# Routed expert stages: gather buffers, one-hot pairs, expert table and output weighing rearranged

## What was changed

Eight gather buffers take the place of four. The second half of the one-hot pairs, in_tile times the column number, is no longer made by GpSimd: ACT makes it for the first two of four parts (32 small activations with a constant scale), DVE for the other two. DVE computes the table of expert offsets behind the row numbers instead of ahead of them. ACT multiplies the loaded outputs by the share, both choices in the first routed stage and one of two in the last stage, so that DVE adds 128x512 at a time.

```diff
     TILES = (2 * B * T + E * (P - 1)) // P
     PAIRS = 2 * N
     PART = PAIRS // 4
-    AHEAD, HELD = 4, 4
+    BY_ACT = 2
+    AHEAD, HELD = 8, 4
     LOADS = 4
+    WEIGHED = (0,) if final else (1, 0)
     assert TILES <= P and TILES % LOADS == 0
     GATE, UP, DOWN, ROW = 0, hidden, 2 * hidden, 2 * hidden + CHUNKS * C
              "xn_ready", "norm_turned", "norm_taken")
     S = {n: core.sem(n) for n in names}
     gathered = [core.sem(f"gathered_{i}") for i in range(AHEAD)]
...
             nc.gpsimd.memset(mask[:, N, :], 0.0).then_inc(S["counted"], 1)
             nc.gpsimd.memset(hid[:, :, hidden:WIDE], 0.0).then_inc(S["padded"], 1)
-            pool.wait_ge(S["constants"], 3)
-            for part in range(4):
-                mine = slice(part * PART, (part + 1) * PART)
-                pool.wait_ge(S["tiles_marked"], part + 1)
-                nc.gpsimd.tensor_tensor(put[:, mine, 1, :], in_tile[:, mine, :],
-                                        steps16[:, mine].unsqueeze(2).to_broadcast([P, PART, TILES]), ALU.mult).then_inc(S["pairs_put"], 1)
             def gather(t):
                 if t >= AHEAD:
                     pool.wait_ge(S["turned"], t - AHEAD + 1)
...
                 if m % PART == 0:
                     pe.wait_ge(S["places_marked"], m // PART + 1)
                     pe.wait_ge(S["tokens_put"], m // PART + 1)
-                    pe.wait_ge(S["pairs_put"], m // PART + 1)
+                    if m // PART < BY_ACT:
+                        pe.wait_ge(S["pairs_put"], m // PART + 1)
+                    else:
+                        pe.wait_ge(S["pairs_by_dve"], m // PART + 1 - BY_ACT)
                 last = nc.tensor.matmul(ids, at_place[:, m, :], put[:, m, :, :], start=(m == 0), stop=(m == PAIRS - 1))
             last.then_inc(S["ids_full"], 1)
...
                 mine = slice(part * PART, (part + 1) * PART)
                 act.wait_ge(S["tiles_marked"], part + 1)
                 nc.scalar.activation(put[:, mine, 0, :], in_tile[:, mine, :], ACT.Copy, scale=number[:, 0:1]).then_inc(S["tokens_put"], 1)
+                if part < BY_ACT:
+                    for m in range(part * PART, (part + 1) * PART):
+                        last = nc.scalar.activation(put[:, m, 1, :], in_tile[:, m, :], ACT.Copy, scale=float(m))
+                    last.then_inc(S["pairs_put"], 1)
             def take(t):
                 act.wait_ge(S["down_full"], t + 1)
...
                     nc.scalar.copy(hid_T[:, (t - 1) % 2, :], hid_bank[:, (t - 1) % 2, 0:WIDE]).then_inc(S["hid_taken"], 1)
                 if t >= 2:
                     take(t - 2)
-            if not final:
-                for b in range(B):
-                    act.wait_ge(S["norm_turned"], b + 1)
-                    nc.scalar.copy(core.xT[:, b * T:(b + 1) * T], turn_bank[:, :]).then_inc(S["norm_taken"], 1)
+            def weigh(b):
+                act.wait_ge(y_loaded[b], 32)
+                for k in WEIGHED:
+                    for n in range(b * TB, (b + 1) * TB):
+                        last = nc.scalar.activation(y_all[:, k, n, :], y_all[:, k, n, :], ACT.Copy, scale=share[:, k, n:n + 1])
+                    last.then_inc(S["weighed"], 1)
+            for b in range(B + 2):
+                if b < B:
+                    weigh(b)
+                if not final and b >= 2:
+                    act.wait_ge(S["norm_turned"], b - 1)
+                    nc.scalar.copy(core.xT[:, (b - 2) * T:(b - 1) * T], turn_bank[:, :]).then_inc(S["norm_taken"], 1)
         @block.vector
         def _(dve):
...
                 nc.vector.tensor_tensor(at_place[:, mine, :], steps16[:, :].unsqueeze(1).to_broadcast([P, PART, P]),
                                         place16[:, mine].unsqueeze(2).to_broadcast([P, PART, P]), ALU.is_equal)\
                   .then_inc(S["places_marked"], 1)
-            step(nc.vector.tensor_tensor(reached[:, :, :], tile_at[:, :].unsqueeze(2).to_broadcast([P, TILES, E - 1]),
-                                         begin[:, 1:E].unsqueeze(1).to_broadcast([P, TILES, E - 1]), ALU.is_ge))
-            step(nc.vector.tensor_reduce(chosen_by[:, :], reached[:, :, :], AX_X, ALU.add))
-            nc.vector.tensor_scalar(choice[:, :], chosen_by[:, :], float(ROW), None, ALU.mult).then_inc(S["experts_ready"], 1)
+                if part >= BY_ACT:
+                    dve.wait_ge(S["tiles_marked"], part + 1)
+                    nc.vector.tensor_tensor(put[:, mine, 1, :], in_tile[:, mine, :],
+                                            steps16[:, mine].unsqueeze(2).to_broadcast([P, PART, TILES]), ALU.mult).then_inc(S["pairs_by_dve"], 1)
             dve.wait_ge(S["ids_full"], 1)
             step(nc.vector.tensor_scalar(late[:, :], ids[:, 1, :], float(N), None, ALU.is_ge))
...
             step(nc.vector.tensor_tensor(token[:, :], token[:, :], spare_row[:, :], ALU.subtract))
             step(nc.vector.tensor_tensor(token[:, :], token[:, :], held[:, :], ALU.mult))
             nc.vector.tensor_tensor(write_row[:, :], token[:, :], spare_row[:, :], ALU.add).then_inc(S["ids_ready"], 1)
+            step(nc.vector.tensor_tensor(reached[:, :, :], tile_at[:, :].unsqueeze(2).to_broadcast([P, TILES, E - 1]),
+                                         begin[:, 1:E].unsqueeze(1).to_broadcast([P, TILES, E - 1]), ALU.is_ge))
+            step(nc.vector.tensor_reduce(chosen_by[:, :], reached[:, :, :], AX_X, ALU.add))
+            nc.vector.tensor_scalar(choice[:, :], chosen_by[:, :], float(ROW), None, ALU.mult).then_inc(S["experts_ready"], 1)
             for t in range(TILES + 1):
                 if t < TILES:
...
             for b in range(B):
                 dve.wait_ge(y_loaded[b], 32)
-                for k in range(2):
-                    for j in range(TB):
-                        n = b * TB + j
-                        last = nc.vector.scalar_tensor_tensor(core.x[:, n, :], y_all[:, k, n, :], share[:, k, n:n + 1], core.x[:, n, :],
-                                                              ALU.mult, ALU.add)
+                mine = slice(b * TB, (b + 1) * TB)
+                for at, k in enumerate((1, 0)):
+                    if k in WEIGHED:
+                        dve.wait_ge(S["weighed"], len(WEIGHED) * b + WEIGHED.index(k) + 1)
+                        last = nc.vector.tensor_tensor(core.x[:, mine, :], y_all[:, k, mine, :], core.x[:, mine, :], ALU.add)
+                    else:
+                        for n in range(b * TB, (b + 1) * TB):
+                            last = nc.vector.scalar_tensor_tensor(core.x[:, n, :], y_all[:, k, n, :], share[:, k, n:n + 1], core.x[:, n, :],
+                                                                  ALU.mult, ALU.add)
                     last.then_inc(S["added"], 1)
-                    dve.wait_ge(S["added"], 2 * b + k + 1)
+                    dve.wait_ge(S["added"], 2 * b + at + 1)
                 if not final:
                     if b > 0:
                         apply(b - 1)
```

More of the change, by code:

```diff
@@ L1289, in stage_routed @@
     names = ("router_loaded", "weights_loaded", "padded", "counted", "constants", "logits_full", "chosen", "diff_ready", "exp_ready",
-             "ranks_full", "experts_ready", "tiles_marked", "places_marked", "tokens_put", "pairs_put", "ids_full", "ids_ready",
-             "turned", "taken", "up_full", "silu_done", "hidden_done", "hid_turned", "hid_taken", "down_full", "y_ready", "added", "var_ready", "rstd_ready",
+             "ranks_full", "experts_ready", "tiles_marked", "places_marked", "tokens_put", "pairs_put", "pairs_by_dve", "ids_full", "ids_ready",
+             "turned", "taken", "up_full", "silu_done", "hidden_done", "hid_turned", "hid_taken", "down_full", "y_ready", "weighed", "added", "var_ready", "rstd_ready",
              "xn_ready", "norm_turned", "norm_taken")
```

## The program it belongs to

```python
def _L1_ffn_ref(x, Wr, Wg, Wu, Wd):          # x = x + this(_layernorm(x)), twice
    logits = jnp.einsum('bsh,he->bse', x, Wr)
    probs = jax.nn.softmax(logits, axis=-1)
    topk_w, topk_idx = jax.lax.top_k(probs, 2)
    topk_w = topk_w / jnp.sum(topk_w, axis=-1, keepdims=True)
    ...
    gate = jax.nn.silu(jnp.einsum('th,ehi->tei', xf, Wg))
    hidden = gate * jnp.einsum('th,ehi->tei', xf, Wu)
    out = jnp.einsum('tei,eih,te->th', hidden, Wd, cw)
```

## Where the time went without the edit

| | |
|---|---|
| median of the runs | 4407.77 us |
| the profiled execution's own time, its span | 4411.97 us, 4410.2 us |
| first routed stage: first gather issued to first load of `y_all` issued | 3237.86 to 3464.91 us |
| second routed stage, the same | 4145.05 to 4376.62 us |
| starts of two successive turns early in the second stage's loop | 4156.41 and 4158.70 us |
| last group of 16 one-hot matmuls in the second stage | 4140.18 us, lasting 2.08 |

### Profiler output for the unedited kernel

How to read it: one execution, slowest core, us unless ns; L and a number is a source line. 1 busy time by engine, 2 the same in 40 slices (tenths; PEclk the granted TensorE clock), 3 DMA queues, 4 the chain that set the end, 5 groups by cost and what they waited for, 6 DMA issues and landing times. The chain is left out here.

```text
span 4410.2 us, 71551 instructions
## 1 busy us (share of the span) xinstructions
PE 3563.4 (81%) x22546; PEld 2159.9 (49%) x22546; DVE 3017.5 (68%) x5767; ACT 2380.8 (54%) x4446; POOL 1838.1 (42%) x1734
## 2 busy tenths in 40 slices
PE   3888876799999999999997768989768568888585
PEld 1444455466666666666665623333445322322453
DVE  3666646799998989899996746666342467776423
ACT  1433420699999999999994012323223245555232
POOL 2222101577777666677762032323056410110364
PEclk9988987999999999999997879999879779999698
DMA  2221111111111111111111021212101221210212
GB/s 58 47 49 38 33 49 33 22 26 24 25 24 25 24 25 24 22 27 25 26 22 48 15 72 35 61 34 58 49 26 44 69 54 42 51 39 15 62 43 86
DMA packets 142916, 171.59 MB, mean 39 GB/s; under 512 B 21016, under 2 KB 104156, under 8 KB 142560
## 3 DMA queue, kind: packets, MB, share of 16 engines
q1 hardware_dynamic: 131056, 144.09, 13.7%
q0 software_dynamic: 9216, 18.89, 1.5%
q10 hardware_dynamic: 2304, 4.20, 0.3%
HBM read 86.89 MB, written 36.18 MB: 28 GB/s over the span
## 5 line engine op out<-in xcount | busy, mean ns | idle before, releaser
L796 ACT ACTIVATE probs<-score_bank 128x1024 f32<-128x1024 f32 (+1 forms) x576 | 563.0, 978 | 827.5 <-PE score_bank L673 825.3
L935 DVE TENSOR_REDUCE maxima<-max_bank 128x2 f32<-128x1024 f32 (+2 forms) x576 | 667.6, 1161 | 413.6 <-PE max_bank L633 412.9
L2290 POOL TENSOR_TENSOR g<-knorm,e_tab 128x512 f32<-128x512 f32 (+3 forms) x512 | 450.7, 912 | 372.1 <-ACT knorm L2128 354.5
L688 PE MATMUL out_bank<-probs,v 128*32 128x256 f32 (+2 forms) x4352 | 429.4, 410 | 0.9 <-ACT probs L796 0.6
L673 PE MATMUL score_bank<-q,k 64*128 64x512 bf16 (+4 forms) x1536 | 316.3, 373 | 121.3 <-DVE maxima L935 55.5
L1828 PE MATMUL proj_bank<-xT,pack 128*128 128x512 f32 x768 | 386.6, 613 | 21.4 <-issue 11.4
L633 PE MATMUL max_bank<-k,q 62*128 62x512 bf16 (+5 forms) x1536 | 323.1, 379 | 43.6 <-DMA q<-v_scratch 20.7
L127 POOL TENSOR_TENSOR rstd<-var_eps,minus_half 128x4 f32<-128x4 f32 x64 | 65.0, 1015 | 687.0 <-DVE var_eps L122 686.9
L1874 PE MATMUL y_bank<-v,pT 128*128 128x128 f32 x2560 | 322.6, 284 | 29.1 <-ACT scaled L2159 29.1
L1874 PEld LDWEIGHTS y_bank<-v,pT 128*128 128x128 f32 x2560 | 311.4, 200 | 31.7 <-issue 31.7
L1848 PE MATMUL s_bank<-k,q 128*128 128x512 f32 (+3 forms) x1024 | 299.6, 435 | 4.2 <-POOL q L2272 2.6
(11 more groups left out here) (275 smaller groups left out, 8223.5 us busy)
## 6 DMA issues: line engine op xcount, KB each, us to landing
swapped<-crossed SPq DMA_DIRECT2D x256, 128.0 KB, 2.3
q<-g_scratch SPq DMA_DIRECT2D x96, 128.0 KB, 2.9
xcur<-xT SPq DMA_DIRECT2D x40, 256.0 KB, 2.3
y_all<-expert_rows SPq DMA_DIRECT2D x32, 256.0 KB, 5.3
a_scratch<-parts SPq DMA_DIRECT2D x16, 384.0 KB, 2.5
k<-a_scratch SPq DMA_DIRECT2D x96, 64.0 KB
q<-a_scratch SPq DMA_DIRECT2D x96, 64.0 KB
g_scratch<-parts SPq DMA_DIRECT2D x16, 384.0 KB, 2.5
```

Of the source, the lines that this page charges most:

```text
L688: last = nc.tensor.matmul(out_bank[ST * r:ST * (r + 1), g % OP, low:high], v[:, place, j, cfg.khead(g * HG + r), :], probs[:, where, r % 2 ...
L796: nc.scalar.activation(probs[:, (g * NS + o) % SLOTS, :, 0:width], score_bank[:, o % SP_, :, 0:width], ACT.Exp, scale=cfg.scale).then_inc( ...
L935: nc.vector.tensor_reduce(out, found, AX_X, ALU.max).then_inc(max_free, 1)
L2290: last = nc.gpsimd.tensor_tensor(part(g[:, m % 2], i), knorm[:, 0:WIDTH[i]], part(e_tab[:, parity(m)], i), ALU.mult)
```

## Timing with the edit

The edit saved 2.3% of the run time.

The changed kernel takes 4312.8 us, the median of four runs from 4300.5 to 4329.7. The kernel before took 4411.1 us beside it, four runs from 4405.2 to 4424.9. The ratio is 0.9767, with a 95% interval from 0.9741 to 0.9792: 98 us less, where 100 were forecast.

The account below looks back on a forecast made before the run. The prediction took gathers queued behind unready scatters to bound the tile loops, then GpSimd's issue, with VectorE pacing the routing. Savings of 79 + 10 + 7 + 4.5 = 100 us from 4407.77 gave 4307 us, range 4294 to 4330.

Parts of the forecast that it names:

- The loop: Tile loops of both routed stages: eight buffers leave GpSimd's issue, 2.55 us a tile, as bound; 190 us each, 79 us saved.
- a limit on outstanding gathers: Rival for the tile loops: the number of gathers outstanding counts; with the scatter later, loops of 227 and 231 us, 4398 us.
- filling and draining: Ends of each tile loop: added to 72 x 2.55 us to give the estimated 190 us.
- The routing: One-hot parts before each tile loop: without GpSimd, VectorE needs about 3.5 us a part, not 5.4; 10 us saved together.
- The expert table behind the row numbers: Between routing and tile loop: the moved table hides under the first gather's landing.
- The weighing: After each tile loop: ACT weighs, VectorE does two additions of some 1.2 us a batch; saves 7 us, then 4.5.
- late start: First stage's weighing: taken off the saving of about 1.1 x 8 us, leaving 7 us.
- The chance of slower: Tile loops: more outstanding gathers queue on the one software DMA queue, 3.4 us a tile, 4430 us; chance of slower 0.01.
- the six stretches: Three stretches in each of two routed expert stages that set the end, among them routing, tile loop and weighing.

## Looking back

### Why the prediction was right in its sum, and which terms missed

The main cause of the 98 us is that four gather buffers became eight. With only that changed in the kernel before, it took 4329.6 us against 4411.4; with everything changed but the buffers it took 4392.3.

**The loop.** The prediction said that GpSimd, which issues gathers and scatters in turn, kept a gather behind the scatter of a tile whose result y wasn't ready, so that two tile times had to hold some 6 us, 3.0 to 3.1 a tile, and that more buffers would leave GpSimd's issue time of about 2.55 us as the bound. This held. One round in the kernel before:

```profile
3401.84 0.33 PE L1431 MATMUL turn_bank<-ident,xg 128*128 128x128 f32 x1
...
3403.20 0.27 ACT L1499 COPY y<-down_bank 128x128 f32<-128x128 f32 x1 [0.19 <-PE down_bank L1454]
...
3403.74 0.98 POOL L1395 DMA_INDIRECT expert_rows<-y,write_row  x1 [0.36 <-ACT y L1499]
...
3405.03 0.97 POOL L1385 DMA_INDIRECT xg<-token_rows,read_row  x1 [0.30 <-issue]
...
3408.18 0.33 PE L1431 MATMUL turn_bank<-ident,xg 128*128 128x128 f32 x1 [0.67 <-DMA xg<-token_rows,read_row]
```

The turn at 3401.84 us is that of tile t+3; the y and the scatter are tile t's; the gather behind it is that of tile t+5, which TensorE turns at 3408.18, two tile times after the first row. The terms that the prediction listed, y copy, scatter, gather issue and landing, take 5.0 us here. The other 1.4, TensorE's work from the turn to the copy of y, it did not name, though its 6 us, two tile times as measured, held them.

Issuing the scatter one tile later gave most of the gain with four buffers (loops of 194 us instead of 227 and 232), which a limit on outstanding gathers would not allow. With eight buffers GpSimd issues every 1.28 us without a pause, and with half the gathers left out, their issues and their transfers both, the loops fell from 186.7 to 176 us. The size was a little too small: 79 us forecast, 84.8 measured, because filling and draining were allowed 6 us over 72 x 2.55 and took 3.

GpSimd's busy time hides this bound. It is 141 of the loop's 186.7 us, 75%, while TensorE is busy 177.6. But 143 gaps of 0.30 us belong to the issues, and 141 + 43 = 184 us.

**The routing.** VectorE makes two one-hot matrices for each of four parts, in_tile (which tile) and at_place (which row of it), and before the change GpSimd multiplied in_tile beside it. The prediction was that VectorE would run free of GpSimd, about 3.5 us a part instead of 5.4, and save 5 us a stage. It saved 5.2 in each, and a part without a product on VectorE took 3.5 us. In the second stage before, the first at_place stood here:

```profile
4119.63 2.29 DVE L1566 TENSOR_TENSOR at_place<-steps,place 128x2048 bf16<-128x2048 bf16 x1
```

It ended at 4121.92 us, GpSimd's product at 4123.87, and the in_tile that started at 4121.83 ended at 4125.09, 1.22 us after GpSimd and 3.26 after its start: nearly its time alone, 1.36, counted from where GpSimd stopped. In the changed kernel, with no product on GpSimd, every in_tile took 1.35 us. The Trainium skill, page "SBUF — State Buffer", section "Who interferes with whom", says that a VectorE instruction with two inputs in SBUF contends with a GpSimd instruction that reads SBUF; the trace agrees.

**The expert table behind the row numbers.** It was expected to cost nothing, hidden under the first gather's landing. That held but for 0.1 and 0.3 us: its comparison took 0.75 us instead of 2.66, and the table was there 1.6 to 1.7 us before the first turn of a tile, but the first gather's issue was 0.24 and 0.23 us longer, and that turn began 3.1 us after it in both stages, where it began after 3.0 and 2.7.

**The weighing.** This is the step that missed: 7 us forecast for the first stage and 4.5 for the last, 4.0 and 3.1 measured. The prediction had ACT do the products, two additions on VectorE at some 1.2 us a batch, 1.1 less than the eight products before, and a late start of some 2 us off the sum. Two additions of 128x512 took 1.42 us and not 1.2; they take 0.69 each in the last stage too, where GpSimd does nothing beside them. In the first stage GpSimd's rstd, the norm's factor of a batch, runs beside them. It took 1.39 us, and 1.04 beside the products before:

```profile
3477.22 1.04 POOL L127 TENSOR_TENSOR rstd<-var_eps,minus_half 128x4 f32<-128x4 f32 x1 [3.70 <-DVE var_eps L122]
```

VectorE waited about 0.24 us for it in each batch but the last; so a batch went from 4.77 us to 4.09, 0.68 less and not 1.1. The late start, which ACT's four first products cause, was within what was allowed: the first addition starts 5.3 us after the first load was issued, where VectorE used to start after 4.0. By this, 8 x 0.68 less 1.3 is the 4 us measured. In the last stage a batch went from 2.35 to 1.90 us, 0.45 less where 0.55 was forecast, and VectorE waited for ACT 0.4 us in the first two batches.

No run put routing, table or weighing back one by one. Their shares are read from the timelines, 17.5 us together; the run with everything changed but the buffers gives their sum by time, 19 us.

**The chance of slower.** That more outstanding gathers would queue and land later didn't come about: the median from issue to landing stayed at 2.6 us.

The terms that missed, 6 us too little in the loop and 4.4 too much in the weighing, nearly cancelled by luck: the forecast terms sum to 100.5 us, the six stretches lost 102.2. Of the 5.8 us between the forecast 4307 and the measured 4312.8, 3.4 come from the kernel before, which took 4411.1 us beside the changed one and 4407.8 when the forecast was made.

### What to carry to other kernels

Where one queue issues both the fetches ahead and the stores behind, count how many tile times lie between the result that the store waits for and the fetch queued after it; buffers that seem to be four ahead may be two. Either another buffer or issuing the store one tile later frees the loop, and buffers beyond that pay only while the pipeline fills and drains: here five gave 34 to 37 us of the 40 to 45 a loop, and the three beyond it 7 to 8 more. Judge an issuing engine by the distance between its issues and not by its busy time, and when VectorE is given other instructions, look at what GpSimd does beside them and whether VectorE waits for it.

### What the runs showed of the hardware

- An indirect DMA of 128 rows of 512 bytes holds GpSimd 0.97 us (gather) or 0.99 (scatter), and the next starts 0.30 later; from issue to landing it takes 2.5 to 2.6 and 2.3 us in the median, whether four or eight gathers may be outstanding. The Trainium skill, page "Perfetto Trace Analysis", section "DMA Instruction — SWDGE (GPSIMD)", says that such an instruction ends in the profile when its descriptors are made and not when the data has moved; these numbers agree.
- With the expert table computed beside the first gather, that gather's issue took 1.43 and 1.30 us in the two stages, against 1.19 and 1.07 before. The four other kernels that compute the table there show 1.43 and 1.30 as well, and the kernel before with eight buffers 1.19 and 1.07. It was not tested apart from another difference that the same kernels share: GpSimd had then been idle for some 51 us and not 5, as it made no products.
- An addition of 128x512 f32 takes VectorE 0.69 us, with or without a small GpSimd instruction beside it.
- Small ACT instructions queue closely: sixteen of 128x72 bf16 took 2.53 us, 0.16 each; eight of 128x128 f32 took 2.44 us, 0.30 each.
